# Silu as one ScalarE function, decays in pairs, and a new order of TensorE's additions in a Mamba and mixture-of-experts kernel

**Profile.** The page is one execution under the profiler, slowest core; times in us unless marked ns, Lnnn a source line. Parts: engine busy times, 40 slices in busy tenths (PEclk is TensorE's granted clock), DMA queues, the critical chain, the costliest instruction groups (busy, mean ns, idle before and its releaser), DMA issues. The chain is left out here.

```text
span 1196.0 us, 14723 instructions
## 1 busy us (share of the span) xinstructions
PE 936.4 (78%) x4488; PEld 593.2 (50%) x4488; DVE 868.8 (73%) x1265; ACT 533.7 (45%) x1159; POOL 579.9 (48%) x449
## 2 busy tenths in 40 slices
PE   3467667887987999799979897999889878767714
PEld 1022233566555655565646654665556556666501
DVE  2286988888889689969897889888997984333210
ACT  1534534535553546454554555465536433422301
POOL 1164557345664367545664556456744672231041
PEclk9678889999999999899989999999999999998956
DMA  4110113446444445443444435345444463464400
GB/s 117 36 62 36 54 45 129 138 162 204 140 146 155 141 135 191 146 158 126 162 165 162 161 135 188 133 153 181 143 158 155 163 202 124 142 214 152 126 29 9
DMA packets 81536, 160.72 MB, mean 134 GB/s; under 512 B 12337, under 2 KB 55442, under 8 KB 81458
## 3 DMA queue, kind: packets, MB, share of 16 engines
q1 hardware_dynamic: 77362, 151.38, 38.2%
q0 software_dynamic: 4096, 8.40, 2.2%
HBM read 143.35 MB, written 16.38 MB: 134 GB/s over the span
## 5 line engine op out<-in xcount | busy, mean ns | idle before, releaser
L556 POOL TENSOR_TENSOR hc<-h,c_rows 128x1024 f32<-128x1024 f32 x128 | 306.6, 2395 | 310.2 <-DVE h L1002 263.6
L1002 DVE TENSOR_TENSOR_SCAN h<-decay,carry,bank 128x512 f32<-128x512 f32 x256 | 327.5, 1279 | 25.6 <-ACT decay L586 0.9
L827 PE MATMUL bank<-hc,ident 128*128 128x512 f32 x512 | 266.8, 647 | 0.0
L994 DVE TENSOR_TENSOR bank<-dx,bank 128x512 f32<-128x512 f32 x256 | 177.2, 692 | 48.9 <-PE bank L771 40.7
L790 PEld LDWEIGHTS bank<-xsT,w_tile 128*128 128x128 f32 x960 | 130.1, 206 | 117.6 <-issue 108.3
L790 PE MATMUL bank<-xsT,w_tile 128*128 128x128 f32 x960 | 144.7, 298 | 51.7 <-DVE th_gate L1011 38.7
L586 ACT ACTIVATE decay<-delta,a_neg 128x512 f32<-128x512 f32 x256 | 169.4, 713 | 0.4 <-DVE delta L1183 0.3
L1011 DVE SCALAR_TENSOR_TENSOR th_gate<-th_gate,bank 128x512 f32<-128x512 f32 x120 | 81.2, 676 | 107.2 <-ACT th_gate L617 106.3
L617 ACT ACTIVATE th_gate<-bank 128x512 f32<-128x512 f32 x120 | 71.5, 596 | 179.3 <-PE bank L790 178.9
L827 PEld LDWEIGHTS bank<-hc,ident 128*128 128x128 f32 x512 | 105.0, 206 | 82.9 <-issue 76.7
L801 PE MATMUL bank<-xsT,w_tile 128*128 128x128 f32 x960 | 134.5, 286 | 0.0
(11 more groups left out here) (157 smaller groups left out, 1066.5 us busy)
## 6 DMA issues: line engine op xcount, KB each, us to landing
w_tile<-in_L_attn_experts SPq DMA_DIRECT2D x120, 768.0 KB, 4.4
c_rows<-c_dram SPq DMA_DIRECT2D x64, 512.0 KB, 5.1
xs<-xs_dram SPq DMA_DIRECT2D x120, 64.0 KB, 3.9
ys_dram<-ys SPq DMA_DIRECT2D x120, 64.0 KB, 4.1
x_in<-in_L_attn_hidden_states SPq DMA_DIRECT2D x8, 256.0 KB, 2.9
out<-y_out SPq DMA_DIRECT2D x8, 256.0 KB, 2.4
xs_dram<-h SPq DMA_DIRECT2D x2, 960.0 KB, 6.4
xs_dram<-hn,slot POOLq DMA_INDIRECT x64
```

The source lines that it names most:

```text
L556: pool.tensor_tensor(out=hc[:, n % 2, :, :], in0=h[:, n % 2, :, :], in1=c_rows[:, m % 2, n % 2 * T:(n % 2 + 1) * T].unsqueeze(1).to_broadc ...
L827: last = pe.matmul(state_bank[half][:, :], ident[:, :], hc[:, n % 2, half, :], start=False, stop=(n == NS - 1))
L994: dve.tensor_tensor(out=u_bank[:, :], in0=dx[q][:, half, :], in1=b_bank[:, :], op=ALU.mult).then_inc(u_ready, 1)
L1002: dve.tensor_tensor_scan(out=h[:, n % 2, half, :], data0=decay[:, n % ND, half, :], data1=u_bank[:, :], initial=carry[q][:, n, half:half + ...
```

**Timings so far.**

| What | Before |
|---|---|
| median time of three runs | 1194.38 us |
| time of the profiled execution | 1197.71 us |
| its span in the trace | 1196.0 us |
| busy share: PE, DVE, ACT, POOL | 78%, 73%, 45%, 48% |
| first and last gating of a chunk's output (line 1142) | 151.3 us, 999.4 us |
| ScalarE table loads named at the decays, L717, L697 | 13, 8, 7 |

**Task.**

```python
# Mamba block: 256 channels, 16 states for each
xi, z = jnp.split(x @ in_proj_w, 2, axis=-1)
xi = silu(causal_conv4(xi) + conv_b)
dbc = xi @ x_proj_w
delta = softplus(dbc[..., :64] @ dt_proj_w + dt_proj_b)
Bm, Cm = dbc[..., 64:80], dbc[..., 80:]
# over time t, for each channel and state:
h = exp(delta * A) * h + (delta * xi) * Bm
y = sum over states of h * Cm
out = ((y + D_skip * xi) * silu(z)) @ out_proj_w
# experts, width 512, top 2 of 8 for each token
ye = (silu(hs @ Wg[e]) * (hs @ Wu[e])) @ Wd[e]
# then: layer norm, x + gelu(x @ U1 @ V1 + b1) @ U2 @ V2 + b2, layer norm
```

**Change tried.**

- Every silu becomes one ScalarE function (Silu) that reads PSUM; the Tanh with the VectorE or GpSimd steps behind it goes away, and with it the factors of one half in the weights.
- ScalarE makes the decays of two states in every fourth unit instead of one state in every second.
- TensorE's additions of a state are split: one half ahead of a tile's turning, one half behind it. B is spread at the end of the even units instead of in the middle of the odd ones.
- `h` gets three buffers instead of two, the products `hc` four instead of two. Some steps move by a few units, the Ln follows its Exp at once, and the split of B and C into bf16 parts is made with fewer intermediate steps.

```diff
+NHB = 3
+NC_BUF = 4
...
# ScalarE
-                    act.activation(th_gate[:, i % 2, :], g_bank[:, :], ACT.Tanh, scale=0.5).then_inc(th_gate_ready, 1)
+                    act.activation(silu_gate[:, i % 2, :], g_bank[:, :], ACT.Silu).then_inc(silu_ready, 1)
...
-                        take(f"A_xi{half}", s, th_conv[:, half, :], misc[:, :], func=ACT.Tanh, scale=0.5,
-                             bias=half_b[:, half:half + 1])
+                        take(f"A_xi{half}", s, act_x[:, half, :], misc[:, :], func=ACT.Silu,
+                             bias=b_conv[:, half:half + 1])
...
-                        act.activation(th_z[:, half, :], gate_z[q][:, half, :], ACT.Tanh, scale=0.5).then_inc(th_z_ready, 1)
+                        take(f"A_z{half}", s, gate_z[q][:, half, :], misc[:, :], func=ACT.Silu)
...
-                    n = k // 2 + 2
-                    if k % 2 == 1 and s.has("B") and n < NS:
-                        decays(s, "B", n)
-                    if k % 2 == 1 and s.has("A") and n >= NS:
-                        decays(s, "A", n - NS)
+                    if k % 4 == 1:
+                        for n in (k // 2 + 2, k // 2 + 3):
+                            if s.has("B") and n < NS:
+                                decays(s, "B", n)
+                            if s.has("A") and n >= NS:
+                                decays(s, "A", n - NS)
...
# TensorE, in one unit
+                    add_state(s, k, 0)
                     for stage, g in (("tail", k + UNITS), ("D", k)):
                         if s.has(stage):
                             tile_first(s, stage, g)
-                    if s.has("B"):
-                        if k % 2 == 1 and k < UNITS - 1:
-                            spread_b(s, "B", (k + 1) // 2)
+                    add_state(s, k, 1)
                     if s.has("A") and k == UNITS - 1:
                         spread_b(s, "A", 0)
                     for stage, g in (("tail", k + UNITS), ("D", k)):
                         if s.has(stage):
                             tile_second(s, stage, g)
+                    if s.has("B") and k % 2 == 0 and k < UNITS - 2:
+                        spread_b(s, "B", k // 2 + 1)
...
-                    if s.has("B") and k % 2 == 1 and k > 1:
-                        add_state(s, "B", k // 2 - 1)
...
# VectorE
-            def tile_silu(s, stage, g):
-
-                i = tile_at(g, 1)
-                if i is not None:
-                    dve.wait_ge(th_gate_ready, s.count(stage, NT, i + 1))
-                    dve.scalar_tensor_tensor(out=th_gate[:, i % 2, :], in0=th_gate[:, i % 2, :], scalar=1.0,
-                                             in1=g_bank[:, :], op0=ALU.add, op1=ALU.mult).then_inc(silu_ready, 1)
```

More of the change, by code:

```diff
@@ L65 @@
 WHEN = {
-    "C_last": 0, "C_gate": 2, "B_init": 3, "C_squares": 5, "C_norm": 6, "C_route": 9, "C_choose": 10, "C_expo": 10, "C_slots": 11,
-    "C_weigh": 12, "C_scatter": 12,
+    "C_last": 0, "C_gate": 2, "B_init": 3, "C_squares": 5, "C_norm": 6, "C_route": 9, "C_choose": 10, "C_expo": 13, "C_slots": 11,
+    "C_weigh": 14, "C_scatter": 12,
     "E_gather": 22, "E_combine": 28,
-    "F_act": 8, "F_norm": 21,
-    "A_load": 7, "A_squares": 10, "A_norm": 11, "A_silu": 18, "A_one": 19, "A_gate": 20,
+    "F_act": 9, "F_norm": 21,
+    "A_load": 7, "A_squares": 10, "A_norm": 11,
     "A_split": 24, "A_soft": 25, "A_delta": 27, "A_dx": 27, "C_store": 28, "C_rows": 29,
@@ L135, in build @@
         b_conv = sb("b_conv", [P, NH])
-        half_b = sb("half_b", [P, NH])
         w_x = sb("w_x", [P, NH, R + 2 * NS])
@@ L177, in build @@
         halo = [sb(f"halo{q}", [P, NTAP - 1]) for q in range(2)]
-        conv = work[:, 0:NH, :]
-        th_conv = work[:, NH:, :]
-        th_z = sb("th_z", [P, NH, T])
+        bc_parts = sb("bc_parts", [3 * 2 * NS, 2, T])
         act_x = sb("act_x", [P, NH, T])
@@ L184, in build @@
         bc = [sb(f"bc{q}", [3 * 2 * NS, T], BF16) for q in range(2)]
-        bc_full = th_z[0:3 * 2 * NS, 0, :]
-        bc_rest = th_z[0:3 * 2 * NS, 1, :]
-        bc_mid = sb("bc_mid", [3 * 2 * NS, T], BF16)
+        bc_full = bc_parts[:, 0, :]
+        bc_rest = bc_parts[:, 1, :]
         bc_rest2 = tokens[0:3 * 2 * NS, :, :].rearrange("p j d -> p (j d)")
@@ L194, in build @@
         decay = sb("decay", [P, ND, NH, T])
-        h = sb("h", [P, 2, NH, T])
+        h = sb("h", [P, NHB, NH, T])
         carry = [sb(f"carry{q}", [P, NS, NH]) for q in range(2)]
-        hc = sb("hc", [P, 2, NH, T])
+        hc = sb("hc", [P, NC_BUF, NH, T])
         c_rows = sb("c_rows", [P, 2, 2 * T])
@@ L237, in build @@
         xsT = sb("xsT", [P, 2, P])
-        th_gate = sb("th_gate", [P, 2, FFN])
+        silu_gate = sb("silu_gate", [P, 2, FFN])
         hid = sb("hid", [P, 2, FFN])
@@ L275, in build @@
         ss1_ready, ms1_ready, rstd1_ready, xn_ready = sem("ss1_ready"), sem("ms1_ready"), sem("rstd1_ready"), sem("xn_ready")
-        halo_ready, halo_saved, conv_ready, act_x_ready = (
-            sem("halo_ready"), sem("halo_saved"), sem("conv_ready"), sem("act_x_ready"))
+        halo_ready, halo_saved = sem("halo_ready"), sem("halo_saved")
         centred, centred2, w_in_scaled = sem("centred"), sem("centred2"), sem("w_in_scaled")
-        th_z_ready, th_one_ready, gate_z_ready = sem("th_z_ready"), sem("th_one_ready"), sem("gate_z_ready")
         rest_ready, mid_ready, rest2_ready, bc_ready = sem("rest_ready"), sem("mid_ready"), sem("rest2_ready"), sem("bc_ready")
@@ L300, in build @@
             sem("x_turned"), sem("xT_taken"), sem("y_filled"), sem("y_taken"), sem("gate_filled"), sem("up_filled"))
-        th_gate_ready, silu_ready, hid_ready = sem("th_gate_ready"), sem("silu_ready"), sem("hid_ready")
+        silu_ready, hid_ready = sem("silu_ready"), sem("hid_ready")
         stats_ready, mv_ready, var_ready, rstd_ready, x1_ready, h_act = (
@@ L535, in iteration @@
                         normalize(s, "F", y_out, mv2, rstd_b, rstd_b_ready, y_out, centred2, y_out_ready)
[L536 to L541, removed]
                     if s.has("A") and k == WHEN["A_dx"]:
@@ L553, in multiply_c @@
                     pool.wait_ge(c_loaded[m % 2], s.count("B", 16 * NS // 4, 16 * (m // 2 + 1)))
-                wait(pool, added, s.count("B", NS, n - 1))
-                pool.tensor_tensor(out=hc[:, n % 2, :, :], in0=h[:, n % 2, :, :],
+                wait(pool, added, s.count("B", NS, n + 1 - NC_BUF))
+                total = s.count("B", NS, n)
+                pool.tensor_tensor(out=hc[:, total % NC_BUF, :, :], in0=h[:, total % NHB, :, :],
                                    in1=c_rows[:, m % 2, n % 2 * T:(n % 2 + 1) * T].unsqueeze(1).to_broadcast([P, NH, T]),
@@ L600, in keep_carry @@
                 act.wait_ge(scanned, s.count(stage, NS * NH, (n + 1) * NH))
-                act.activation(carry[q][:, n, :], h[:, n % 2, :, T - 1], ACT.Copy).then_inc(carried, 1)
+                act.activation(carry[q][:, n, :], h[:, s.count(stage, NS, n) % NHB, :, T - 1],
+                               ACT.Copy).then_inc(carried, 1)
             def tile_output(s, stage, g):
@@ L653, in stage_a @@
                     if k == TAKE[f"A_xi{half}"]:
[L655 to L658, removed]
-                        take(f"A_xi{half}", s, th_conv[:, half, :], misc[:, :], func=ACT.Tanh, scale=0.5,
-                             bias=half_b[:, half:half + 1])
+                        wait(act, y_init, s.count("A", 1, 0))
+                        wait(act, dx_ready, s.count("A", 1, 0))
+                        take(f"A_xi{half}", s, act_x[:, half, :], misc[:, :], func=ACT.Silu,
+                             bias=b_conv[:, half:half + 1])
                     if k == TAKE[f"A_z{half}"]:
                         wait(act, y_ready, s.count("A", 1, -1))
[L664 to L668, removed]
-                        act.activation(th_z[:, half, :], gate_z[q][:, half, :], ACT.Tanh, scale=0.5).then_inc(th_z_ready, 1)
+                        take(f"A_z{half}", s, gate_z[q][:, half, :], misc[:, :], func=ACT.Silu)
                     if k == TAKE[f"A_dd{half}"]:
@@ L675, in stage_a @@
                 if k == TAKE["A_BC"]:
-                    act.wait_ge(gate_z_ready, s.count("A", 1, 1))
+                    wait(act, rest2_ready, s.count("A", 1, 0))
+                    wait(act, c_stored, s.count("A", 16, 0))
                     take("A_BC", s, bc_full, misc[0:3 * 2 * NS, :])
@@ L704, in late_steps @@
                         squares(s, "A", x[q], tokens, ss1, ss1_ready)
-                    if k == WHEN["A_one"]:
-                        act.wait_ge(th_z_ready, s.count("A", NH, NH))
-                        act.activation(th_z[:, :, :], th_z[:, :, :], ACT.Identity, bias=1.0).then_inc(th_one_ready, 1)
                     if k == WHEN["A_soft"]:
@@ L714, in late_steps @@
                         act.activation(dt_soft[:, :, :], dt_soft[:, :, :], ACT.Exp, scale=-1.0).then_inc(soft_step, 1)
-                    if k == WHEN["A_soft"] + 1:
```

(62 more changed lines are left out.)

**Outcome.** Slower: a run takes 4.9% more time than it did.

The changed kernel takes 1254.48 us (median of four runs, 1252.81 to 1256.23), beside 1194.81 us of the kernel before on the same chip: a ratio of 1.049 (95% interval 1.0447 to 1.0532), 60 us slower.

A forecast was written before the change was run, and what follows sets the result against it. DVE was taken to set the pace, with PE's work flooring a chunk at about 107 us. A net 6 us a chunk, 7 x 6 = 42 us, plus a few in drain and fill, gave 1148 us, range 1095 to 1192.

The forecast's parts named there:

- Which engines are near their limit: Steady stage, 120 us or about one chunk: PE busy 106.7 us and DVE 102.4, nearly full; ACT only 63.2.
- which one sets the pace: Each state and tile: DVE sets the pace, its silu starting when the scan before ends, long after its Tanh.
- What VectorE's step is worth: Silu step taken from DVE: 15 tiles x 0.66 us, 10 us saved a chunk.
- a few: Drain without the step, and longer buffers while chunk 0 fills: a few us beyond the steady stage's 42.
- What ScalarE pays: Silu/Exp switches on ACT: two 1283 ns loads with every second state, 21 us a chunk; ACT has room, not everywhere.
- 1.2 us of the 1.3 saved in two tiles: Tile after paired decays: silu at 632.4, DVE free about 631.2; about 1.2 us given back where nothing hides it.
- one easy tile: Profiled tile: Tanh ends at 629.55; after the change 4.0 us more work meets 1.14 us idle, silu 2.8 us later.
- idle time and buffers would take up the loads: ACT's 1.14 us idle offsets part of the 4.0 us; buffers and the unloaded tile absorb half the cases.
- The rival I named: Loads and decays delay evictions PE awaits: 2 us per state pair against 1.3 saved, 39 us more, 1233; slower overall 0.16.
- small gaps: PE's small gaps: the new order of additions may close them, no more; a chunk can't fall below about 107 us.

The follow-up runs named there:

- the doubled decays: Kernel with Tanh for every Silu and paired decays, plus each decay repeated into a spare tile nobody reads: 1301.2 us, ratio 1.0916 to the kernel before.

**Why the prediction was wrong.**

**The main cause.** ScalarE makes four decays and two table loads (Exp, then back to Silu) almost in one piece in every second tile, between the eviction of a turned tile and its silu. 7.0 us pass there instead of 3.6 in the other tiles. VectorE's hidden product and, behind it in ScalarE's program, the output eviction that TensorE needs for the next turning wait for that silu. From the eviction of one turned tile to that of the next 9.8 us pass on the mean behind such a burst and 7.4 from the other tile to the next one of its chunk, so most of the 9.8 is the 7.0 ahead of the silu. With Tanh for Silu (none of these switches) and the decays of one state at a time (no bursts), and all the rest of the change kept, the kernel took 1145.8 us instead of 1254.5. Without the switches alone it took 1170.2, without the bursts alone 1204.4. In the steady stage that is 14.4 us for each chunk, all of it, in sum, at the states that follow a burst. The five chunks from the third to the seventh make 72 of the 109 us; 14 lie ahead of the third chunk's scan and 23 behind the start of the eighth's.

**Which engines are near their limit: right; which one sets the pace: only in part.** I had VectorE and TensorE as nearly full and ScalarE as having room. That holds: ScalarE was busy for 495 of 840 us in the changed kernel, and was never short of time in sum. That VectorE's silu starts when the scan before it ends, long after its Tanh, was read from one tile. In chunks 3 to 7 of the kernel before, VectorE stood waiting for the Tanh at 15 of 75 tiles, 30 us in all; at those tiles ScalarE set the pace already.

**What VectorE's step is worth: not confirmed.** I took 10 us a chunk (15 tiles x 0.66 us). With neither switches nor bursts a chunk takes 121.8 us, against 125.8 before: 4 us for all the rest of the change together. In it is a loss of 3.7 us at the one state where the softplus's Ln now stands ahead of the silu (12.3 us instead of 8.6), a step that I had put at nothing; no run moved it back. No run gave VectorE its step back by itself, so its own worth stays open. TensorE is then the fullest engine, busy for 746 of 840 us. The rest of that kernel's 49 us under the one before came where I had put only "a few": the third chunk starts its scan 13 us earlier, and the time after the eighth has started is about 20 us shorter.

**What ScalarE pays: the step that failed.** I had the mechanism: Silu and Exp do need a switch (132 loads with Silu, 30 with Tanh), at 16 us of loads a chunk where I had reckoned 21. I had also the length of the piece (4.0 us more work, the silu 2.8 us later; measured 2.3 us later than the 4.7 us of before, on the mean). From that I reckoned that 1.2 us of the 1.3 saved in two tiles would be given back, and only in half of the cases: some 4 us a chunk. It was 14.4 us, 1.8 on the mean for each pair of states. Two errors are in it. I compared the silu only with the moment when VectorE would be free, and left out the loop behind it: silu, output eviction, turning, eviction, gate product, silu. When the paired decays were moved behind the silu, the loss did not go but moved, to 1264.8 us with 27 loads more: TensorE then waited 120.8 us for output evictions instead of 88.7, and the other half of the states became the long one. And I took one easy tile for the typical one: in it the Tanh began 2.5 us after the eviction of the turned tile, where the mean was 4.7.

**That idle time and buffers would take up the loads: wrong for the idle time.** Where ScalarE does come early to a silu, it waits for the gate product first and loads the table afterwards: with the burst behind the silu it waited 92 us for gate products ahead of 66 loads. The longer buffers for `h` and `hc` are not written or read by any step of the loop above; no run tested what they are worth.

**The rival I named was the outcome.** I gave 2 us for each pair of states against 1.3 saved, 1233 us, as the strongest way to the slower side, by the evictions that TensorE waits for. That is what the runs show. The measured price is 1.8; the 2 us had no working behind them, so that they came near it is in part luck. The gain was too large: 4 us a chunk are 0.5 for each pair.

**The new order of TensorE's additions: about right.** I allowed it to close small gaps and no more. With the old order put back in the changed kernel the time was 1255.1 us, no difference; what it is worth without the switches and bursts was not measured.

**What to carry to other kernels.**

A table switch, or any burst, on an engine that is only half busy is priced by what stands behind it in program order: follow the loop from the delayed instruction through every eviction and product until it closes, and take the longest piece, not the mean. Batching to save switches can lose more than it saves: 236 loads with short pieces took 1204 us, 132 loads with long ones 1254 us. Swapping in a function that needs no switch, at the same place, shows in one run what the switches cost there.

**What the runs showed of the hardware.**

- A table load stood behind the wait of the activation that needed it. With the burst behind the silu, ScalarE waited 92 us for the gate product ahead of 66 loads, and only then loaded, 1.28 us each time.
- TensorE's granted clock fell where TensorE had stood. In the changed kernel it was 1.00 (2.4 GHz) from 760.00 to 770.40 us, with PE busy for 10.27 of 10.40 us. Then TensorE did nothing until 777.16, and from 773.36 to 780.19 the granted clock was 0.50 (1.2 GHz). One addition in that stretch took 1.92 us, and 1.02 us at the full clock. From the first scan of the third chunk to that of the eighth the granted clock was 0.96 before, 0.94 with neither switches nor bursts, 0.91 in the changed kernel and 0.89 with the doubled decays. TensorE was busy for 114.3 us a chunk in the changed kernel and for 110.3 with neither switches nor bursts, with as many instructions in the two traces (2781 and 2778 over the five chunks). So the same products took 4 us a chunk longer; how much of that lies on the path was not measured.
- The same cast on VectorE (64 x 512, f32 to bf16, L1141) took 0.42 us four times and 2.45 to 2.71 us four times in the changed kernel. Each of the long ones lay beside a product `hc` on GpSimd for at least 2.17 us, and none of the short ones did.
